# Fetching a chunk's indices and mask in one transfer, after the row buffer's release

## The diff under test

In the three attention layers, the two small tiles `index` and `extras` become the two halves of one tile `record`, and one transfer of 8 KB fills both. SyncE issues it after both waits, for `gathered` and for `released`; before, the index transfer followed the first wait and the mask transfer the second. POOL and VectorE wait for the one counter `record_in`. The same edit is made in `edge_layer` (conv, gat1) and in `attend_and_scan` (last layer, five buffers).

```diff
@@ edge_layer
-        index = [sb(f"index{b}", [P, S], I32) for b in range(3)]
-        extras = [sb(f"extras{b}", [P, S]) for b in range(3)]
+        record = [sb(f"record{b}", [P, 2, S]) for b in range(3)]
+        index, extras = [r[:, 0, :].bitcast(I32) for r in record], [r[:, 1, :] for r in record]
...
                 sp.wait_ge(gathered[b], 16 + u * 16 * S)
                 sp.sem_inc(pace, 1)
-                sp.dma_start(index[b][:], record[:, 0, :].bitcast(I32)).then_inc(index_in[b], 16)
-
                 sp.wait_ge(released[b], u + 1)
-                sp.dma_start(extras[b][:], record[:, 1, :]).then_inc(extras_in[b], 16)
+                sp.sem_inc(pace, 1)
+                sp.dma_start(record[b][:], source[:, 0:2, :]).then_inc(record_in[b], 16)
...
             def gather(w, a, b):
                 u = w.uses(a, b)
 
-                pool.wait_ge(index_in[b], (u + 1) * 16)
+                pool.wait_ge(record_in[b], (u + 1) * 16)
                 pool.sem_inc(pace, 1)
 
                 pool.wait_ge(released[b], u + 1)
...
                 v.wait_ge(gathered[b], 16 + (u + 1) * 16 * S)
-                v.wait_ge(extras_in[b], (u + 1) * 16)
+                v.wait_ge(record_in[b], (u + 1) * 16)
```

More of the change, by code:

```diff
@@ L922, in edge_layer @@
         all_sems = []
-        index_in, extras_in, gathered, released = (
-            [sem(f"{n}{b}") for b in range(3)] for n in ("index_in", "extras_in", "gathered", "released"))
+        record_in, gathered, released = (
+            [sem(f"{n}{b}") for b in range(3)] for n in ("record_in", "gathered", "released"))
         begun, folded = sem("begun"), sem("folded")
@@ L991, in load_record @@
                 pair = (w.records + a).with_bounds(min_val=0, max_val=CHUNKS_MAX // 2)
-                record = dr["slots"][bass.ds(pair * 2 + (0 if b == TAIL_BUF else b), 1)].rearrange("k p (w s) -> p (k w) s", s=S)
+                source = dr["slots"][bass.ds(pair * 2 + (0 if b == TAIL_BUF else b), 1)].rearrange("k p (w s) -> p (k w) s", s=S)
                 sp.wait_ge(gathered[b], 16 + u * 16 * S)
                 sp.sem_inc(pace, 1)
-                sp.dma_start(index[b][:], record[:, 0, :].bitcast(I32)).then_inc(index_in[b], 16)
                 sp.wait_ge(released[b], u + 1)
-                sp.dma_start(extras[b][:], record[:, 1, :]).then_inc(extras_in[b], 16)
+                sp.sem_inc(pace, 1)
+                sp.dma_start(record[b][:], source[:, 0:2, :]).then_inc(record_in[b], 16)
             visit(sp, kp, 0, load_record)
@@ L1085, in logits @@
                     st.do(v.scalar_tensor_tensor(lg, logit2[:], 0.2, logit2[:], ALU.mult, ALU.max))
-                st.do(v.tensor_tensor(lg, lg, over_dims(extras[b][:], H), ALU.add))
+                st.do(v.tensor_tensor(lg, lg, over_dims(extras[b], H), ALU.add))
                 st.do(v.tensor_reduce(new_top[:], logit[:].rearrange("p s h -> p h s"), X, ALU.max))
@@ L2260, in attend_and_scan @@
         all_sems = []
-        index_in, extras_in, gathered, released = (
-            [sem(f"{n}{b}") for b in range(5)] for n in ("index_in", "extras_in", "gathered", "released"))
+        record_in, gathered, released = (
+            [sem(f"{n}{b}") for b in range(5)] for n in ("record_in", "gathered", "released"))
         pace, begun, g_steps = sem("pace"), sem("begun"), sem("g_steps")
@@ L2270, in attend_and_scan @@
         spare_room = kp["b"][:].rearrange("p t f -> p (t f)")
-        index = [sb(f"index{b}", [P, S], I32) for b in range(5)]
-        extras = [sb(f"extras{b}", [P, S]) for b in range(5)]
+        record = [sb(f"record{b}", [P, 2, S]) for b in range(5)]
+        index, extras = [r[:, 0, :].bitcast(I32) for r in record], [r[:, 1, :] for r in record]
         rows = [sb(f"rows{b}", [P, S, width]) for b in range(5)]
@@ L2346, in load_record @@
                 at = at.with_bounds(min_val=0, max_val=CHUNKS_MAX + 1)
-                record = dr["slots"][bass.ds(at, 1)].rearrange(
+                source = dr["slots"][bass.ds(at, 1)].rearrange(
                     "k p (w s) -> p (k w) s", s=S)
@@ L2371, in gather @@
                 n = w.uses(j, b)
-                pool.wait_ge(index_in[b], (n + 1) * 16)
+                pool.wait_ge(record_in[b], (n + 1) * 16)
                 pool.sem_inc(pace, 1)
@@ L2665, in logits @@
                 v.wait_ge(gathered[b], 16 + (n + 1) * 16 * S)
-                v.wait_ge(extras_in[b], (n + 1) * 16)
+                v.wait_ge(record_in[b], (n + 1) * 16)
                 lg = logit[:, 0:S, :]
```

## What the kernel has to compute

```python
# block 0 ("conv"), 8 heads
logits = jnp.einsum('ehd,ehd->eh', q[dst], k[src]) / jnp.sqrt(jnp.float32(D))
seg_max = jax.ops.segment_max(logits, dst, num_segments=n)
expv = jnp.exp(logits - seg_max[dst])
denom = jax.ops.segment_sum(expv, dst, num_segments=n)
attn = expv / denom[dst]
agg = jax.ops.segment_sum(attn[:, :, None] * v[src], dst, num_segments=n)
...
# block 2 ("gat1" is its first attention), 8 heads
e = jax.nn.leaky_relu(el[src] + er[dst], 0.2)
...
rst = jax.ops.segment_sum(feat[src] * a[..., None], dst, num_segments=n)
...
# block 3 ("m" in the tiles' names), 4 heads, beside a state-space scan over the nodes
e = jax.nn.leaky_relu(s_src[src] + s_tgt[tgt], 0.2)
...
agg = jax.ops.segment_sum(proj[src] * attn[:, :, None], tgt, num_segments=n)
```

## The kernel as it stood

| what | value |
|---|---|
| time, median of 3 runs | 6997.26 us (6995.89 to 7025.18) |
| the profiled execution's own time, its span | 7018.97 us, 7017.2 us |
| busy in the span: DVE, POOL, PE, ACT | 4776.0, 4400.5, 3834.6, 1544.6 us |
| conv, 755 to 2120 us: DVE busy, POOL busy | 1121.40, 953.21 us of 1365 |
| gat1, 3540 to 4800 us: DVE busy, POOL busy | 1001.10, 955.88 us of 1260 |
| last layer, 5275 to 6670 us: DVE busy, POOL busy | 1049.02, 930.56 us of 1395 |
| one gather (L1022, L2379), median | 0.998 us, 928 in each layer |
| idle of POOL between two gathers of a chunk | 0.30 us |
| index and extras transfers | 116 of each in each layer, 4.0 KB each |

### Its profile

One profiled execution on the slowest core, in us unless ns is written; L12 is line 12 of the kernel. 1 busy time (PEld: TensorE's weight loads), 2 busy tenths in 40 slices (PEclk: granted clock), 3 DMA queues, 4 the chain that ended last, 5 costly groups with the idle time before them and its releaser, 6 DMA issues. The chain is left out here.

```text
span 7017.2 us, 76669 instructions
## 1 busy us (share of the span) xinstructions
PE 3834.6 (55%) x19236; PEld 3098.4 (44%) x19237; DVE 4776.0 (68%) x8147; ACT 1544.6 (22%) x3320; POOL 4400.5 (63%) x4182
## 2 busy tenths in 40 slices
PE   3366445454445676676701122225995676777656
PEld 3134333333334666666601111113874565666534
DVE  7667688888883333334477788786866678877766
ACT  3313111221220111111100000001543344444312
POOL 0520577776665777777767777772985777766411
PEclk8687777777777878888855555556997788887877
DMA  2334556556542332232223333332323444444210
GB/s 95 71 95 140 145 162 177 167 160 171 161 128 82 86 89 84 80 91 83 63 78 94 95 92 93 98 88 98 130 87 107 115 146 132 129 134 117 84 37 15
DMA packets 488354, 753.15 MB, mean 107 GB/s; under 512 B 266095, under 2 KB 341433, under 8 KB 481324
## 3 DMA queue, kind: packets, MB, share of 16 engines
q0 software_dynamic: 221280, 560.96, 28.7%
q10 hardware_dynamic: 72136, 118.30, 4.8%
q1 hardware_dynamic: 194816, 72.51, 4.3%
HBM read 744.81 MB, written 87.48 MB: 119 GB/s over the span
## 5 line engine op out<-in xcount | busy, mean ns | idle before, releaser
L2379 POOL DMA_INDIRECT m_rows<-scratch_gat,m_index x928 | 927.3, 999 | 440.0 <-issue 277.2
L1913 POOL DMA_INDIRECT rel_rows<-scratch_x,rel_index x928 | 1017.9, 1097 | 294.3 <-issue 280.9
L1022 POOL DMA_INDIRECT conv_rows<-scratch_kv,conv_index x928 | 928.7, 1001 | 388.4 <-issue 255.0
L1022 POOL DMA_INDIRECT gat_rows<-scratch_gat,gat_index x928 | 931.2, 1003 | 291.7 <-issue 276.1
L1297 PE MATMUL conv_ps<-conv_work,k_ident 128*128 128x264 f32 x1856 | 668.1, 536 | 719.3 <-DVE conv_work L1097 635.5
L1297 PEld LDWEIGHTS conv_ps<-conv_work,k_ident 128*128 128x128 f32 x1856 | 499.1, 276 | 888.0 <-issue 751.0
L2178 PE MATMUL rel_ps<-rel_factor,rel_rows 128*128 128x128 f32 x3712 | 599.1, 337 | 271.0 <-DMA rel_rows<-scratch_x,rel_index 270.3
L2178 PEld LDWEIGHTS rel_ps<-rel_factor,rel_rows 128*128 128x128 f32 x3712 | 581.3, 250 | 283.3 <-DMA rel_rows<-scratch_x,rel_index 177.3
L2449 PE MATMUL m_ps<-m_work,k_ident 128*128 128x256 f32 x1664 | 479.1, 452 | 185.6 <-DVE m_acc L2697 139.4
L724 PE MATMUL gat_ps<-k_ident,gat_cur 128*128 128x128 f32 x50 | 17.2, 448 | 931.7 <-DVE gat_cur L1149 931.7
L2449 PEld LDWEIGHTS m_ps<-m_work,k_ident 128*128 128x128 f32 x1664 | 374.6, 231 | 278.1 <-DVE m_acc L2697 161.0
(11 more groups left out here) (530 smaller groups left out, 9114.7 us busy)
## 6 DMA issues: line engine op xcount, KB each, us to landing
m_bc<-scratch_bc ACTq DMA_DIRECT2D x25, 2048.0 KB
scratch_pairs<-c_logs ACTq DMA_DIRECT2D x25, 1600.0 KB
d_pairs<-scratch_pairs SPq DMA_DIRECT2D x25, 1600.0 KB
conv_rows<-scratch_kv,conv_index POOLq DMA_INDIRECT x928
rel_rows<-scratch_x,rel_index POOLq DMA_INDIRECT x928
gat_rows<-scratch_gat,gat_index POOLq DMA_INDIRECT x928
m_rows<-scratch_gat,m_index POOLq DMA_INDIRECT x928
scratch_runs<-e_runs_sb ACTq DMA_DIRECT2D x1, 6453.1 KB
```

Of the source, the lines that this page charges most:

```text
L1022: pool.indirect_dma_start(out=rows[b][:, s, :], out_offset=None, in_=table, in_offset=bass.IndirectOffsetOnAxis(ap=index[b][:, s:s + 1], a ...
L1913: pool.indirect_dma_start(out=rows[b][:, g, :], out_offset=None, in_=dr["x1"], in_offset=bass.IndirectOffsetOnAxis(ap=index[b][:, g:g + 1] ...
L2379: pool.indirect_dma_start(out=rows[b][:, s, :], out_offset=None, in_=dr["gat3"], in_offset=bass.IndirectOffsetOnAxis(ap=index[b][:, s:s + ...
```

## A guess before measuring

The prediction took VectorE as the limit in conv and POOL's gather issue in gat1, and added the layers' lags to the base: 6997 + 43 (conv) + 2 (gat1) + 13 (last layer) = 7055 us, range 7012 to 7105.

## Measured

The kernel now needs 1.2% more time.

| | before | after |
|---|---|---|
| time, median of 10 runs | 7018.19 us | 7094.59 us |
| ratio | 1 | 1.0117, 95% interval 1.0101 to 1.0133 |
| span of the profiled execution | 7017.2 us | 7092.3 us |
| conv, start of the first gather to start of the last multiplication | 754.8 to 2115.4: 1360.6 us | 751.4 to 2183.6: 1432.2 us |
| gat1, the same | 3540.7 to 4789.4: 1248.7 us | 3608.3 to 4857.1: 1248.8 us |

The kernel is slower, by 75.1 us between the two profiled executions. Of that, 71.6 us lie in conv, 0.1 in gat1 and 6.4 in the last layer, and conv begins 3.4 us earlier. The two medians differ by 76.4 us. The median of before was 6997.26 us over its first three runs and is 7018.19 us over ten.

The account below looks back on a forecast made before the run.

Parts of the forecast that it names:

- Direction and mechanism: Three attention layers: index fetch starts at the buffer's release, so a held-back gather starts some 2.3 us later; 0.8% slower.
- the sum: Whole kernel: 6997 + 43 (conv) + 2 (gat1) + 13 (last layer) = 7055 us.
- conv's term: Conv: VectorE's 21 row waits grow by 2.3 us each, 48 us; others hidden, some lag given back; 43 us counted.
- The added lag: Release to refilling gather: 2.6 us against 0.3, some 2.3 later, from 2.45 us issue to gather and issue 0.16 after release.
- The counts of POOL's holds: POOL held by the release 62 times of 116 in conv (143 us more idleness) and 29 times in the last layer.
- VectorE is the limit in conv: Conv: VectorE taken as the limit, already waiting for rows 21 times, 43.8 us, so only its waits were priced.
- The forecast of 2 us: gat1: bound by POOL issuing gathers; record usable at 4018.5, before POOL reaches that buffer at 4020.83; 2 us counted.
- 13 us were forecast: Last layer: VectorE waits for rows 10 times, 10 x 2.3 = 23 us, some made up before the tile ends; say 13.
- Fewer transfers sooner: Rival, whole kernel: lag absorbed, 348 fewer transfers let gathers land sooner, 6990 us; chance of within 0.5% was 0.26.

## Afterwards

### Why the prediction was right and where it was wrong

The main cause of the measured outcome is that the index fetch now starts when the row buffer is released, and its flight stands between the release and the next gather. In conv a held gather started 0.8 us after the release before and 2.8 to 4.5 us after it now; conv grew from 1360.6 to 1432.2 us, 71.6 of the 75.1 us between the profiled executions. With both transfers kept apart and only issued late, conv took 1432.5 us and the kernel 1.0124 of its time before; with the merged transfer issued as soon as the mask had been read, conv took 1367.8 us and the kernel 1.0034.

- **Direction and mechanism: right.** The forecast was slower by 0.8%, 58 us over the 6997.26 us then known, because a refill held by the release would start 2.3 us later. The measured ratio is 1.0117, 76.4 us. Of the gap of 40 us between 7055 and 7094.59 us, 21 come from the base, whose median rose from 6997.26 to 7018.19 us with more runs, and the rest from the sum.
- **The step that failed: conv's term, 43 us where 71.6 were measured.** It took the 21 waits of VectorE for conv's rows that the profile before lists (43.8 us), let each grow by 2.3 us (48 us), gave some back, and counted every other chunk as hidden by VectorE's work at a tile's end. VectorE's idle time before the first operation on a chunk grew by 72.5 us in all. The 21 chunks that had waited before brought 30.2 of it (43.8 to 74.0 us), 1.4 us each and not 2.3. Another 37 chunks, not on the list before, brought 30.7 us (13.8 to 44.5; 12 of them wait no longer than they had paused before), and the remaining 58 brought 11.6. So over half of the loss came from chunks that the forecast had put at nothing. They were close: from the end of a chunk's last gather instruction to VectorE's first operation on it there mostly pass 2.6 to 3.1 us when VectorE waits for the rows (down to 1.1 in a tile's last chunk), and in those 37 chunks there had passed 1.7 to 4.4 us before. Chunks with under 3.0 us were 50 of 116 before and 86 after. The list is also short of real waits: another 14 idle times of 1.4 to 2.3 us before, 27.3 us in all, are put down to `issue`, though VectorE there starts 2.7 to 3.0 us after the last gather instruction, as it does when it waits for rows. Most likely they are waits for rows too.
- **The added lag was a little low, and its source was misread.** The forecast took 2.45 us from the issue of an index transfer to the gather at 1337.36 us in conv before the change. But that gather is the fourth of its chunk, in the other buffer, and has the ordinary pause of 0.30 us; it waited for nothing. The chunk in the transfer's buffer starts at 1346.25, held by the release:

```profile
1332.09 1.03 POOL L1031 DMA_INDIRECT scratch_x<-conv_cur,conv_node  x1 [0.30 <-issue]
1333.42 1.02 POOL L1022 DMA_INDIRECT conv_rows<-scratch_kv,conv_index  x1 [0.31 <-issue]
...
1346.25 1.00 POOL L1022 DMA_INDIRECT conv_rows<-scratch_kv,conv_index  x1 [2.69 <-DVE conv_work L1097]
```

That 2.45 comes near the 2.70 us which a held refill needed from issue to gather after the change (issued at 1319.85 us) is luck. From release to gather the forecast had 2.6 us after and 0.3 before, where 0.3 is POOL's ordinary pause and not that distance. Worked out from the timelines, a tile's third chunk (buffer 0, fetched while POOL stands idle) has 3.18 us after and 0.79 before, 2.4 more; the fourth (buffer 1, fetched while gathers are under way) has 4.07 or 4.29 us after in tiles of five or four chunks and 1.29 or 0.86 before, 2.8 or 3.4 more.
- **The counts of POOL's holds were too high.** The forecast had POOL held by the release 62 times in conv and 29 times in the last layer. Of these, 12 and 14 are ordinary 0.30 us pauses in the middle of a chunk; 50 and 15 are holds of a chunk's first gather. The sum itself didn't use them.
- **"VectorE is the limit in conv" was half true.** VectorE is busy 1121 of 1361 us, but POOL's order makes a loop with it. Eight gathers take 10.4 us with their pauses, so a tile of five needs 52 us, a scatter 1.3 us more, and POOL's extra pauses at the held refills come on top: 53.3 + 2.4 = 55.7 us before (56.2 measured), and 53.3 + 3.9 + 1.4 = 58.6 us after (58.8 measured). This adds up POOL's time and proves no cause; it shows that in conv POOL has hardly any idle time but these pauses, so that a longer pause is a longer tile. The tile's end work of VectorE, which the forecast counted on, hides only part.
- **gat1: right in outcome, misread in part.** The forecast of 2 us met 0.1 us. POOL's gathers set the pace there. The pair of rows that the forecast compared doesn't belong together: the release at 4015.88 us is of buffer 1, the gather at 4020.83 is the first on buffer 0, which was released at 4005.47. After the change POOL was still not held: apart from the layer's first gather (7.2 us) and one pause of 0.4 us, every chunk's first gather came after the ordinary 0.30 us. The spare is thinner all the same. For a tile's third chunk 2.3 us passed on average between the record's landing and the gather, where a held gather starts 0.87 us after the landing; that leaves 1.4 us.
- **The last layer: within the spread.** 13 us were forecast, 6.4 measured. VectorE's wait for rows grew by 7.7 us over the same 10 times, 0.8 each and not 2.3. With both transfers late and apart it was 51.7 us, against 51.5 after the change and 43.8 to 45.5 in the three executions whose last layer was unchanged, so this growth is real. But the layer's length was 1381.3, 1384.0 and 1387.9 us in those three with the same code, so the 6.4 us of the length can't be told from that spread.
- **Fewer transfers sooner: not so.** The rival that 348 fewer transfers would let gathers land sooner has no support: where VectorE waited for rows, the median from the last gather instruction's end to its start was 2.74 us before, 2.75 after, and 2.80 with the merged transfer issued early.

The Trainium skill, page "DMA: Bandwidth & Descriptors", section "Anatomy of one DMA — SWDGE (gpsimd) path", gives a DMA that GpSimd issues a fixed cost of about 2.0 us, beside a part that grows with its bytes. The transfers here are issued by SyncE, so the figure is not a measure of them, but they behave alike in kind: in conv POOL waited 196.1 us for late transfers of 4 KB and 196.9 us for late ones of 8 KB. The Trainium skill, page "DMA: Bandwidth & Descriptors", section "Rules for kernel authors", says to coalesce many small transfers into one large one; no run here gained from it.

### What to carry to other kernels

Before two transfers are merged, look at the wait of each one: the merged transfer can start only at the later of the two, and if the earlier one feeds what is held by that same event, its whole flight becomes visible. A count of present waits leaves out who will wait: here 21 listed waits became 58. For the price of a new lag, take each consumer's slack in time, chunk by chunk, and the loop between the engines, and let each chunk with less slack than the lag pay the difference. Before a row is used as "transfer to the gather it releases", check that the gather is the first of its chunk, in the transfer's buffer, and that its pause is longer than the ordinary one. If the merge is wanted all the same, find an earlier event that makes the overwrite safe (here the last read of the mask, 3.2 us before the release).

### What the runs showed of the hardware

The flight of a small transfer was not a constant. By the semaphore updates in the traces, conv's 116 records of 8 KB after the change landed 1.5 to 3.4 us after their issue; a gather that they held started 0.87 us after the landing. The record issued at 1319.85 us took 1.83 us, the one issued at 1330.75 us took 3.27 us. The DMA engines' busy share was 0.23 from 1320 to 1322 us and 0.72 from 1331 to 1334. Over all of conv's records the same holds: the median was 1.80 us for the 32 whose first 1.5 us met a busy share under one half, and 3.14 us for the other 84. Gathers under way alone don't explain it: in gat1 POOL gathers nearly all the time, and the median flight was 1.85 us, at a busy share of 0.34 (0.54 in conv). The Trainium skill, page "DMA: Bandwidth & Descriptors", section "Queues, rings and completion order", says that each DMA engine takes turns between its queues a packet at a time. Such a turn behind gather packets would fit, but no run isolated it.
